# Attention and top-2 experts on one core: three PSUM banks for each kind of score, maxima turned by VectorE, hinted loops

### What is the reference?

```python
xn = _layernorm(x, axis=-1)
# attention, causal, with rotary embedding
qkv = jnp.einsum('bti,oi->bto', xn, W_qkv)      # split in q, k, v; 16 heads of 32
q = _apply_rope(q, cos_sin)
k = _apply_rope(k, cos_sin)
scores = jnp.einsum('bhqd,bhkd->bhqk', q, k) / np.sqrt(HEAD_DIM)
scores = jnp.where(causal[None, None], scores, -jnp.inf)
attn = jax.nn.softmax(scores, axis=-1)
o = jnp.einsum('bhqk,bhkd->bhqd', attn, v)
s = jnp.einsum('bti,oi->bto', o, W_out)
# the experts: top 2 of 8, silu(xn We_gate) * (xn We_up), then We_down
g = _silu(_L0_ffn_ref(xn, router_w, router_b, we_gate, we_up, we_down))
x = x + s * g
```

### What was edited?

- S scores: three banks, one head in each, in place of two units of two heads. TensorE signals, and VectorE reduces, each head by itself.
- T scores: three banks in place of two. A bank's wait is now for its own former user (`bank_before`), also where the count of an iteration is no multiple of three.
- The negated maxima are split in two f32r parts in place of three bf16 ones (`KM` is 98 in place of 99), and VectorE turns them with one 32x32-block transpose; the M matmuls and ScalarE's copy are gone. Eight DMAs bring the rows to the q operand where three did.
- T and S come one by one at half slots (`ORDER`), and the reciprocals (R), the final product (O) and its store (U) are placed in other rounds.
- The loops of all five engines in this stage carry a hint for the back edge.

```diff
 KQ = 3 * DH
-KM = KQ + 3
+KM = KQ + 2
 
 AHEAD = 19
 
-PR, AR, SU, TR = 16, 8, 2, 2
+PR, AR, SU, TR = 16, 8, 3, 3
+
+ORDER = "TSTSTSTS"
...
         for r in range(NR):
-            for h in range(QUAD):
-                put(r, h, "T", r, h)
-                put(r - AHEAD, h, "S", 2 * r + h // 2, h % 2)
+            for x, kind in enumerate(ORDER):
+                h = ORDER[:x].count(kind)
+                if kind == "T":
+                    put(r, x / 2, "T", r, h)
+                else:
+                    put(r - AHEAD, x / 2, "S", 2 * r + h // 2, h % 2)
...
-            put(done, 3.5, "M", c)
             put(done, 3.6, "W", c)
             end = self.base[c + 1]
             put(end + 1, 1.5, "Co", c)
             put(end + 1, 2.5, "Cz", c)
-            for k, (r, slot) in enumerate(((1, 3.5), (2, 1.5), (2, 3.5), (3, 1.5))):
+            for k, (r, slot) in enumerate(((1, 3.55), (2, 3.55), (3, 3.55), (4, 3.55))):
                 put(end + r, slot, "R", c, k)
-            put(end + 3, 3.7, "O", c)
-            put(end + 3, 3.8, "U", c)
+            put(end + 5, 3.7, "O", c)
+            put(end + 5, 3.8, "U", c)
...
+def bank_before(i, banks, count):
+
+    return i - banks if i >= banks else max(j for j in range(count - banks, count) if j % banks == i) - count
+
+
...
-        rest = sb("max_rest", [P, 2, QUAD, TPC], f32)
-        mneg = [sb(f"neg_max_parts{n}", [P, TPC, P], bf16) for n in range(2)]
-        mrow = [sb(f"neg_max_rows{n}", [3 * QUAD, CH], f32r) for n in range(2)]
+        mneg = sb("neg_max_parts", [P, 2, 2, QUAD, TPC], f32r)
+        mrow = sb("neg_max_turned", [P, 2, DH], f32)
...
-        s_ps = [ctx.enter_context(nc.psum_tensor(f"attend_s_psum{n}", [P, 2, CH], f32)) for n in range(SU)]
+        s_ps = [ps(f"s_psum{n}") for n in range(SU)]
         t_ps = [ps(f"t_psum{n}") for n in range(TR)]
...
-            with engine.Fori(1, NIT - 1) as i:
+            with nc.Fori(1, NIT - 1, engines=bass.OrderedEngineSet([engine.engine]), hint_back_edge=True) as i:
...
-                    sp.wait_ge(m_used, it * CPB + n + 1)
+                    sp.wait_ge(m_turned, it * CPB + n + 1)
                     sp.sem_inc(moved_on, 1)
-                    for part in range(3):
-                        sp.dma_start(qt[n][KQ + part:KQ + part + 1, :, :].bitcast(f32),
-                                     mrow[n % 2][part * QUAD:(part + 1) * QUAD, :].bitcast(f32))\
-                          .then_inc(m_in[n % 2], 16)
+                    rows = TPC * QUAD
+                    for g in range(P // DH):
+                        for part in range(2):
+                            src = mrow[g * DH + part * rows:g * DH + (part + 1) * rows, n % 2, :]
+                            sp.dma_start(qt[n][KQ + part:KQ + part + 1, :, :].bitcast(f32)
+                                         .rearrange("p h (t g q) -> p (h t) g q", g=P // DH, q=DH)[:, :, g, :],
+                                         src).then_inc(m_in[n % 2], 16)
...
-            with sp.Fori(0, NIT // 2 - 1) as i:
+            with nc.Fori(0, NIT // 2 - 1, engines=bass.OrderedEngineSet([sp.engine]), hint_back_edge=True) as i:
...
-                    if kind == "S" and k == 1:
+                    if kind == "S":
                         c, t, piece, hp = p.units[n]
+                        h, i = 2 * hp + k, 2 * n + k
                         w = CH if piece < c else (t + 1) * P
                         s = c % 2
-                        dve.wait_ge(s_full, own * NS + n + 1)
-                        nc.vector.tensor_reduce(mx[:, s, 2 * hp:2 * hp + 2, t, piece], s_ps[n % SU][:, :, 0:w],
+                        dve.wait_ge(s_full, own * 2 * NS + i + 1)
+                        nc.vector.tensor_reduce(mx[:, s, h, t, piece:piece + 1], s_ps[i % SU][:, 0:w],
                                                 AX, ALU.max).then_inc(s_used, 1)
-                        if (t, piece, hp) != (TPC - 1, c, QUAD // 2 - 1):
+                        if (t, piece, h) != (TPC - 1, c, QUAD - 1):
                             continue
 
                         done = own * CPB + c + 1
-                        dve.wait_ge(s_used, own * NS + n + 1)
+                        dve.wait_ge(s_used, own * 2 * NS + i + 1)
                         nc.vector.tensor_reduce(m4[:, s, :, :], mx[:, s, :, :, 0:c + 1], AX, ALU.max)\
                             .then_inc(m4_done, 1)
 
-                        reached(dve, m_full, done - 2)
                         dve.wait_ge(m4_done, done)
-                        top, low = m4[:, s, :, :], rest[:, s, :, :]
-                        parts = [mneg[s][:, :, j * QUAD:(j + 1) * QUAD].rearrange("p t h -> p h t") for j in range(3)]
-                        nc.vector.tensor_scalar(parts[0], top, -1.0, None, ALU.mult).then_inc(m_hi, 1)
+                        top = m4[:, s, :, :]
+                        high, low = mneg[:, s, 0, :, :], mneg[:, s, 1, :, :]
+                        nc.vector.tensor_scalar(high, top, -1.0, None, ALU.mult).then_inc(m_hi, 1)
                         dve.wait_ge(m_hi, done)
-                        nc.vector.scalar_tensor_tensor(out=low, in0=top, scalar=-1.0, in1=parts[0], op0=ALU.mult,
-                                                       op1=ALU.subtract).then_inc(m_rest, 1)
-                        dve.wait_ge(m_rest, done)
-                        nc.vector.tensor_copy(parts[1], low).then_inc(m_mid, 1)
-                        dve.wait_ge(m_mid, done)
-                        nc.vector.tensor_tensor(parts[2], low, parts[1], ALU.subtract).then_inc(m_done, 1)
+                        nc.vector.scalar_tensor_tensor(out=low, in0=top, scalar=-1.0, in1=high.bitcast(f32),
+                                                       op0=ALU.mult, op1=ALU.subtract).then_inc(m_lo, 1)
+
+                        reached(dve, m_in[s], (own * 2 + c // 2) * 128)
+                        dve.wait_ge(m_lo, done)
+                        nc.vector.transpose(mrow[:, s, :], mneg[:, s, :, :, :].bitcast(f32)
+                                            .rearrange("p j h t -> p (j h t)")).then_inc(m_turned, 1)
...
-                    elif kind == "M":
-                        _, i = p.before_m(n)
-                        act.wait_ge(m_full, own * CPB + n + 1)
-
-                        reached(act, m_in[n % 2], (own * 2 + n // 2) * 48)
-                        nc.scalar.activation(mrow[n % 2][:, :], t_ps[(i + 1) % TR][0:3 * QUAD, :], ACT.Copy)\
-                            .then_inc(m_used, 1)
...
-                if k == 0:
-                    reached(pe, s_used, own * NS + n - SU + 1)
-                dst = s_ps[n % SU][:, k, :]
+                i = 2 * n + k
+                reached(pe, s_used, own * 2 * NS + bank_before(i, SU, 2 * NS) + 1)
+                dst = s_ps[i % SU]
                 if piece == c:
                     nc.tensor.matmul(dst[:, w - P:w], idb[:, :], mask[:, :], start=True, stop=False,
                                      skip_group_check=True)
                 last = nc.tensor.matmul(dst[:, 0:w], qt[c][0:KQ, h, t * P:(t + 1) * P],
                                         kt[par][0:KQ, h, piece * CH:piece * CH + w], start=piece < c, stop=True,
                                         skip_group_check=True)
-                if k == 1:
-                    last.then_inc(s_full, 1)
-
...
-                    elif kind == "M":
-                        _, i = p.before_m(n)
-                        pe.wait_ge(m_done, own * CPB + n + 1)
-                        reached(pe, t_used, it * NTB + i + 2 - TR)
-                        reached(pe, m_used, own * CPB + n)
-                        for t in range(TPC):
-                            last = nc.tensor.matmul(t_ps[(i + 1) % TR][:, t * P:(t + 1) * P], mneg[n % 2][:, t, :],
-                                                    idb[:, :], start=True, stop=True)
-                        last.then_inc(m_full, 1)
                     elif kind == "T":
                         i = n * QUAD + k
                         c, kb = p.rounds[n]
                         if (kb, k) == (0, 0):
-                            pe.wait_ge(m_in[c % 2], (own * 2 + c // 2 + 1) * 48)
-                        for m in range(CPB):
-                            m_ahead, before = p.before_m(m)
-                            if before + 1 == i and ("M", m_ahead, m, 0) in part:
-                                pe.wait_ge(m_used, (own + m_ahead) * CPB + m + 1)
-                        reached(pe, t_used, own * NTB + i - TR + 1)
-                        if isinstance(own, int) and own == 0 and i < TR:
-
-                            pe.wait_ge(m_used, lead)
+                            pe.wait_ge(m_in[c % 2], (own * 2 + c // 2 + 1) * 128)
+                        reached(pe, t_used, own * NTB + bank_before(i, TR, NTB) + 1)
...
-            with pe.Fori(0, NIT // 2 - 1) as i:
+            with nc.Fori(0, NIT // 2 - 1, engines=bass.OrderedEngineSet([pe.engine]), hint_back_edge=True) as i:
```

(17 more changed lines are left out.)

### What did one profiled run look like?

One profiled execution on the slowest core, in us unless ns is written; L12 is line 12 of the kernel. 1 busy time (PEld: TensorE's weight loads), 2 busy tenths in 40 slices (PEclk: granted clock), 3 DMA queues, 4 the chain that ended last, 5 costly groups with the idle time before them and its releaser, 6 DMA issues. The chain is left out here.

```text
span 4890.3 us, 91809 instructions
## 1 busy us (share of the span) xinstructions
PE 4610.1 (94%) x28700; PEld 2956.1 (60%) x28700; DVE 2993.7 (61%) x4126; ACT 2484.4 (51%) x4895; POOL 1869.2 (38%) x1752
## 2 busy tenths in 40 slices
PE   7999959999999999999999999988999999999898
PEld 5777744444444444444444444437999999999743
DVE  4555557666565666666666666635666666666565
ACT  2222213555455555555555545555666666666511
POOL 2333332455344544454445534551111111111254
PEclk9999977999999999999999999998999999999999
DMA  4555562322332133313332233106777777777698
GB/s 176 184 183 183 184 187 66 86 63 72 83 90 72 53 92 83 84 54 79 88 81 64 68 86 87 43 27 230 234 237 234 237 233 237 234 233 239 233 327 290
DMA packets 350303, 711.02 MB, mean 145 GB/s; under 512 B 21840, under 2 KB 54736, under 8 KB 343632
## 3 DMA queue, kind: packets, MB, share of 16 engines
q1 hardware_dynamic: 277696, 530.23, 37.2%
q0 software_dynamic: 26880, 88.10, 5.2%
q10 hardware_dynamic: 45456, 89.14, 4.9%
HBM read 495.05 MB, written 210.76 MB: 144 GB/s over the span
## 5 line engine op out<-in xcount | busy, mean ns | idle before, releaser
L1013 ACT ACTIVATE attend_probsT<-attend_t_psum 128x512 f32<-128x512 f32 (+3 forms) x2560 | 1303.2, 534 | 1126.5 <-PE attend_t_psum L1096 1056.6
L964 DVE TENSOR_REDUCE attend_piece_max<-attend_s_psum 128x2 f32<-128x1024 f32 (+3 forms) x1280 | 1333.4, 1056 | 860.0 <-PE attend_s_psum L1054 854.4
L909 POOL TENSOR_TENSOR attend_prob_pairs<-attend_probsT 128x512 f32<-128x512 f32 x768 | 959.4, 1278 | 548.5 <-ACT attend_probsT L1013 548.5
L1096 PE MATMUL attend_t_psum<-attend_operands_q_rows,attend_operands_k_rows 99*128 99x512 f32 (+3 forms) x2560 | 1097.8, 430 | 8.9 <-ACT attend_probsT L1013 6.2
L1054 PE MATMUL attend_s_psum<-attend_operands_k_rows,attend_operands_q_rows 96*128 96x512 f32 (+3 forms) x2560 | 1063.6, 419 | 11.6 <-issue 10.4
L1219 DVE TENSOR_TENSOR experts_weights_part<-experts_raw,experts_weights_part 128x512 fp32r<-128x512 f32 x876 | 629.7, 751 | 159.5 <-ACT experts_weights_part L1214 142.5
L1096 PEld LDWEIGHTS attend_t_psum<-attend_operands_q_rows,attend_operands_k_rows 99*128 99x128 f32 x2560 | 507.8, 199 | 336.4 <-ACT attend_probsT L1013 247.2
L1241 POOL TENSOR_TENSOR experts_hidden_part<-experts_hidden,experts_hidden_part 128x256 fp32r<-128x256 f32 x288 | 235.3, 817 | 1075.0 <-ACT experts_hidden_part L1283 1075.0
L1106 PE MATMUL attend_o_psum<-attend_probsT,attend_operands_v_blocks 128*32 128x512 f32 (+3 forms) x5120 | 620.2, 557 | 0.1
L1054 PEld LDWEIGHTS attend_s_psum<-attend_operands_k_rows,attend_operands_q_rows 96*128 96x128 f32 x2560 | 519.0, 204 | 138.0 <-DVE attend_piece_max L964 69.6
L1214 ACT ACTIVATE experts_weights_part<-experts_raw 128x512 fp32r<-128x512 f32 x876 | 506.0, 618 | 22.4 <-DMA experts_raw<-in_wg 21.3
(11 more groups left out here) (137 smaller groups left out, 4438.0 us busy)
## 6 DMA issues: line engine op xcount, KB each, us to landing
experts_raw<-in_wg SPq DMA_DIRECT2D x73, 1024.0 KB, 5.2
experts_raw<-in_wu SPq DMA_DIRECT2D x73, 1024.0 KB, 5.2
experts_raw<-in_wd SPq DMA_DIRECT2D x73, 1024.0 KB, 6.2
attend_operands_k_rows<-kT_parts SPq DMA_DIRECT2D x48, 1024.0 KB, 12.2
attend_operands_q_rows<-qT_parts SPq DMA_DIRECT2D x192, 256.0 KB, 4.8
experts_x_rows<-sorted_rows SPq DMA_DIRECT2D x73, 512.0 KB, 7.3
expert_rows<-experts_y_rows ACTq DMA_DIRECT2D x72, 512.0 KB, 7.6
qT_parts<-project_rotated_part SPq DMA_DIRECT2D x128, 256.0 KB
```

The costliest lines, as they stand in the source:

```text
L909: nc.gpsimd.tensor_tensor(pair[:, mine % AR, :], pt[:, a % PR, :], pt[:, b % PR, :], ALU.add)\
L964: nc.vector.tensor_reduce(mx[:, s, 2 * hp:2 * hp + 2, t, piece], s_ps[n % SU][:, :, 0:w], AX, ALU.max).then_inc(s_used, 1)
L1013: nc.scalar.activation(pt[:, i % PR, 0:w], t_ps[i % TR][:, 0:w], ACT.Exp, scale=SCALE)\
L1096: nc.tensor.matmul(dst[:, 0:CH - off], kt[par][0:KM, k, kb * P:(kb + 1) * P], qt[c][0:KM, k, off:CH], start=not diag, stop=True, skip_grou ...
```

### How fast was the old version?

| what | before |
| --- | --- |
| median of three runs | 4902.7 us |
| the profiled execution, its own time | 4892.39 us |
| its span in the profile | 4890.3 us |
| TensorE busy over the span | 4610.1 us (94%) |
| VectorE, ScalarE, GpSimd busy | 2993.7, 2484.4, 1869.2 us |
| 1500 to 2000 us (attention): TensorE, VectorE, ScalarE, GpSimd busy | 479.88, 320.50, 273.40, 242.07 us |
| granted TensorE clock there | 0.96 |
| 830 to 3150 us: T weight loads (L1096) that waited for an exponential (L1013) | 605 times, 213.7 us |
| 830 to 3150 us: T mask matmul (L1094) that waited for "issue" | 6 times, 19.8 us, longest 3.7 |
| one exponential of 128x512 (L1013), 1500 to 2500 us | 598 ns |

### What was expected?

The prediction took attention to be bound by TensorE, near 97% busy between about 830 and 3200 us. 4902.7 - 92 - 38 - 14 + 20 gave about 4779 us, put at 4770 for rounds with narrow S; range 4715 to 4850.

### Faster or slower?

New time over old: 0.9525, so faster.

The changed kernel takes 4666.3 us, the median of four runs (4658.84 to 4669.02), against 4897.7 us for the kernel before in four runs: a ratio of 0.9525, with a 95% interval of 0.9507 to 0.9543.

The account below looks back on a forecast made before the run.

Parts of the forecast that it names:

- The M matmuls: Attention, last T to V: without TensorE's transposition of the maxima, 0.6 us saved 64 times, 38 us.
- T waits for its bank: Attention rounds: a third bank ends about 0.24 us of wait and refill in 24 of 40 rounds, 16 iterations: 92 us.
- rounds with narrow S: Attention rounds said to lose more to the exponentials, so the forecast went from about 4779 to 4770 us.
- Hinted loops: TensorE's attention loop: seven back edges each show a gap of 2 to 3.7 us; the hint gives 14 us back.
- VectorE costs 20 us: Attention: one-head maxima leave VectorE little slack and its prologue grows by about 6 us; 20 us lost in all.
- The forecast's way to 4930 us: Attention: VectorE becomes the limit, 0.25 us more wait in 640 rounds, or maxima rows land late; chance of slower 0.07.

### Why the forecast had the direction right and the size wrong

The change took 231 us off. By undoing its parts on the chip it divides so: the third T bank 83 to 88 us, hinted loops 78 to 83, the turning of the maxima by VectorE (with the moved reciprocals, product and store) 64, S one head at a time about 5 (not clearly resolved). So the third T bank and the hinted loops, in nearly equal parts, are the main causes of the gain. The main cause of the miss is the loops: forecast 14 us, measured about 80. The M matmuls (the four by which TensorE turned the maxima of a query chunk) add 26 us to the miss, and the 20 us that VectorE was to cost, and did not, add to it too.

- **T waits for its bank: right.** The forecast took 0.24 us, 0.14 of delay and 0.1 of refill, in 24 of 40 rounds of 16 iterations, 92 us, and some 9 more for rounds with narrow S. With a third T bank against two, all else equal, the kernel took 4666.3 us against 4754.0. From 830 to 3150 us, in the full rounds whose starts the trace has, the third T begins 0.37 to 0.39 us after its S in 216 of 320 with two banks, and 0.23 to 0.24 in 228 of 319 with three. Distances between the starts of matmuls gave this; the idle time of TensorE's matmuls did not show it, since each is modelled as busy until 0.4 us after its start, and only the waits of its weight loads point to it (782 waits for an exponential with two banks, 252 with three).
- **Hinted loops: the failing step.** The forecast said that seven back edges of TensorE's loop show a gap of 2 to 3.7 us, and that the hint for the back edge gives 14 us back. The trace has six such gaps, of 2.8 to 3.7 us, 19.8 us in all. Three things were left out, all in the trace of the kernel before. A second gap of 1.4 to 2.3 us follows 3 to 4 us later (at 1566.67 us, "issue"), six times. In the iterations between, where TensorE's loop is unrolled and does not branch, ScalarE still does, and TensorE waits 1.2 to 1.5 us for it, 7 times. And behind each of the six back edges the granted clock is 0.50, the 1.2 GHz level, for 17 us, of which up to half is lost. With plain loops put back the changed kernel took 4749.6 us, 83 more; with hints alone the kernel before took 4823.3, 78 less. Estimated from the clock of the whole span (0.966 without and 0.977 with hints, in the changed kernel), up to 54 of the 83 us are clock and not gaps. The Trainium skill, in "Advanced Engine Details and Errata", section "Control Flow Timing", gives a compare-and-branch about 108 ns. The gap here at a plain back edge is 2.8 to 5.0 us, by that figure an estimated 26 to 46 times the branch itself; what the rest is, the traces do not name. The Trainium skill's page "TensorE: Matmul & The Clock Gate", section "HAM oscillation — how this bites in real kernels", tells of a kernel whose matmuls, after each wait for a transfer, begin at the lower rate; the 0.50 behind each back edge agrees. The seven waits for ScalarE, of 1.2 to 1.5 us, left the clock at 1.00.
- **Which loop it is: not asked, and it matters.** The forecast spoke only of TensorE's loop. With the hint on that loop alone the changed kernel took 4735.0 us, 15 us less than with none; with it on the loops of the other four engines alone 4703.1 us, 47 less. With only TensorE's loop hinted, VectorE stood 3.3 to 3.7 us at its plain back edge in each of 13 iterations, and TensorE waited 1.3 to 1.7 us for it each time: three banks of scores do not bridge that.
- **The M matmuls: right mechanism, too small.** The forecast took 0.6 us for each of 64, 38 us. With hinted loops and the old banks in both, the kernel in which VectorE turns the maxima took 64 us less than the one with M matmuls (4759.6 against 4823.3). The forecast had measured one M of the quick kind (0.20 us idle ahead of it), 0.94 us from the last T to V, against 0.35 that it called usual. No row shows that 0.35; in full rounds without M it is 0.56 to 0.59 us in 96 of 109, with an S between (in the round that was measured it has no record), so this M cost nearer 0.4 us. But one in four waited 1.75 us for VectorE's last small operations, 25 us in all from 830 to 3150 us, and others 9.7 us in all for an exponential. The clock fell as well: behind 15 of the 16 long waits it was 0.50 for 3.4 us or more. Three views of the kernel before show why one in four is so late: VectorE's cast of 16 elements, 0.21 us as a rule, took 1.18 and the subtraction behind it, 0.23 as a rule, 1.21, while GpSimd ran its additions of 1.24 us each:

```profile
1426.41 1.18 DVE L983 CAST attend_neg_max_parts<-attend_max_rest 128x16 bf16<-128x16 f32 x1
1427.63 1.21 DVE L985 TENSOR_TENSOR attend_neg_max_parts<-attend_max_rest,attend_neg_max_parts 128x16 bf16<-128x16 f32 x1
```

```profile
1426.22 4.97 POOL L909 TENSOR_TENSOR attend_prob_pairs<-attend_probsT 128x512 f32<-128x512 f32 x4 [2.62 <-ACT attend_probsT L1013]
```

```profile
1429.08 0.59 PE L1074 MATMUL attend_t_psum<-end_operands_identity_bf,attend_neg_max_parts 128*128 128x128 bf16 x4 [1.76 <-DVE attend_neg_max_parts L985]
```

  The Trainium skill, "SBUF — State Buffer", section "SBUF: two separate sides", says that VectorE and GpSimd share a pair of ports, and that whichever starts first has it for its whole instruction; for VectorE this holds of operations in a two-port mode or with two inputs in SBUF. The cast's end (1427.59) right behind the end of GpSimd's first addition (about 1427.46, 1426.22 plus a quarter of 4.97), and the subtraction's (1428.84) right behind that of the second (about 1428.70), fit. That GpSimd is the cause is not shown, as no run here took its additions away. After the change TensorE no longer waits for this chain, and its two operations took 174 to 176 ns in each of 64 times.
- **VectorE costs 20 us: did not happen.** The step was that three single banks leave VectorE too little slack and lengthen the prologue by 6 us. The instructions cost what was forecast (681 ns a head), but in the changed kernel TensorE's matmuls waited for a maximum once, 0.7 us, and the weight loads of S 63 us in all where it was 136 before. The prologue, from the first S to the first T, took 41.9 us (730.59 to 772.53) where it took 45.3 (731.58 to 776.89). With two T banks, three single S banks were 5.5 us faster than two units of two heads (4754.0 us against 4759.6), in intervals that overlap.
- **The rivals.** The forecast's way to 4930 us was VectorE as the limit, or rows of maxima that come late: neither showed. No matmul of T waited for a transfer, with eight small ones in place of three.

The terms as forecast, 92, 38 and 14 less 20, make 124 us (133 with the 9 for narrow S); as measured, 88, 64, 80 and 5 make 237, where 231 were seen. The range was too narrow on the fast side because no term in it was allowed to be larger than read.

### What carries over to other kernels?

Where TensorE is the limit, look at the granted clock behind every gap of more than a us before pricing the gap: here the clock was, by estimate, up to two thirds of what the hinted loops gave (54 of 83 us). Look for back edges in every engine's trace, not only in TensorE's, and hint them all: an engine that is idle a quarter of the time on average still stops the others if it stands 3 us at once and the buffers hold less. And read short waits from the distances between starts of equal instructions; a wait of 0.14 us that the idle time of the matmuls does not show cost, with its refill and in hundreds of rounds, 83 to 88 us.

### What did the runs show of the hardware that was not expected?

- At a plain loop's back edge TensorE was held for 2.8 to 5.0 us and VectorE for up to 3.7 us, with "issue" named; ScalarE was idle for 2.6 to 3.0 us ahead of its first exponential, a part of which was the wait for the matmul. With the hint, gaps of 0.9 to 1.5 us were left on TensorE in the changed kernel and hardly any in the kernel before, and none over 0.2 us on VectorE. The body of TensorE's loop has some 2000 matmuls; what the time is spent on, the traces do not say.
- A hinted loop has a gap at its end that the plain one does not show: 1.7 to 2.8 us, once, in four of the five kernels with TensorE's loop hinted. This is the one of the changed kernel:

```profile
2929.70 0.43 PE L1081 MATMUL attend_o_psum<-attend_probsT,attend_operands_v_blocks 128*32 128x128 f32 x8 [1.75 <-issue]
```

- Gaps of 1.2 to 1.8 us were enough for the clock to fall to 0.50 afterwards, sometimes. In the kernel before, the first view, of the 2.9 us from an M matmul that came 1.76 us late, shows it; the second, of the 3.1 us behind a wait of 1.52 us for ScalarE, has a clock of 1.00:

```profile
1429.08:1432.00 2.92, 2.92 (x13) 1.02 (x14) 2.84 (x3) 0.59 (x1) 2.12 (x2) 0.50 1.17 313
1408.90:1412.00 3.10, 3.10 (x32) 1.89 (x32) 1.23 (x1) 2.26 (x5) 0.00 (x0) 1.00 0.60 108
```

- Beside GpSimd's 1.24 us additions, VectorE operations of 0.2 us on 16 elements a partition took 1.2 us, in 16 of 64 cases, and a chain of four tiny operations took 2.9 us.
